# Score maxima on 64 rows of TensorE, and the projection matmuls between them in parts of four

**Profile.** The page is one execution under the profiler, slowest core; times in us unless marked ns, Lnnn a source line. Parts: engine busy times, 40 slices in busy tenths (PEclk is TensorE's granted clock), DMA queues, the critical chain, the costliest instruction groups (busy, mean ns, idle before and its releaser), DMA issues.

```text
span 1379.7 us, 22142 instructions
## 1 busy us (share of the span) xinstructions
PE 1238.0 (90%) x8447; PEld 567.3 (41%) x8448; DVE 856.9 (62%) x1174; ACT 419.1 (30%) x564; POOL 305.9 (22%) x220
## 2 busy tenths in 40 slices
PE   6888888695989999999999999898887899999996
PEld 2233333131433333354445544453333455555552
DVE  7476666142334555543488755638787888878886
ACT  2455555211123121113101012144440343424331
POOL 2011110000100243354555645555610000000000
PEclk9999999898999999999999999999999899999998
DMA  8688884999580787752122221122110565546452
GB/s 312 251 267 286 265 287 147 356 360 380 175 320 17 270 290 262 256 140 51 17 46 32 32 63 2 3 21 22 21 28 24 213 208 191 181 157 214 153 180 75
DMA packets 64779, 226.70 MB, mean 164 GB/s; under 512 B 31208, under 2 KB 36072, under 8 KB 48470
## 3 DMA queue, kind: packets, MB, share of 16 engines
q1 hardware_dynamic: 34872, 157.71, 33.3%
q0 software_dynamic: 25184, 53.10, 15.2%
q10 hardware_dynamic: 4638, 14.69, 3.0%
HBM read 201.56 MB, written 62.56 MB: 191 GB/s over the span
## 4 chain that ended last, share of the span: by engine, by line
PE 67%; DMA 11%; DVE 10%; issue 7%; ACT 3%; ACTq 1%; DVEq 1%; SPq 0%
PE PS L1648 21%; PE PS L1551 8%; PE PS L1623 7%; PE PS L1882 4%; DMA R<-in_basis_s 4%; PE PS L1774 4%; PE PS L1869 4%; PE PS L1487 4%; PE PS L1899 3%; DMA w_d<-W 3%; DVE R L1107 3%; PE PS L1505 2%; PE PS L1795 2%; PE PS L1888 2%; DVE R L1072 2%
## 5 line engine op out<-in xcount | busy, mean ns | idle before, releaser
L723 POOL DMA_INDIRECT bias_d<-R x160 | 268.2, 1676 | 352.1 <-DMA bias_d<-R 228.3
L1648 PE MATMUL PS<-R 128*128 128x512 f16 x1300 | 299.7, 384 | 11.5 <-DMA R<-sup_d 9.9
L1648 PEld LDWEIGHTS PS<-R 128*128 128x128 f16 x1300 | 121.6, 98 | 196.8 <-issue 63.7
L1551 PE MATMUL PS<-R,XX 125*128 125x512 f16 (+2 forms) x612 | 129.4, 344 | 25.8 <-DVE R L837 16.5
L1451 ACT ACTIVATE R<-PS 128x1024 f32<-128x1024 f32 (+1 forms) x100 | 100.4, 1005 | 166.5 <-PE PS L1869 166.5
L1623 PE MATMUL PS<-W,XX 128*128 128x512 f16 x600 | 136.9, 387 | 8.3 <-DVE R L911 7.2
L1072 DVE CUSTOM_DVE_ANT_0 R<-PS,R 128x1250 f16<-128x1250 f32 x80 | 116.8, 1460 | 39.0 <-PE PS L1814 37.1
L1107 DVE SCALAR_TENSOR_TENSOR R<-R,W 128x1024 f32<-128x1024 f32 (+1 forms) x68 | 133.2, 1984 | 8.2 <-ACT R L1451 8.2
L837 DVE TENSOR_SCALAR R<-W,R 125x1250 f16<-125x1250 f16 x160 | 89.5, 605 | 45.4 <-PE PS L1551 41.6
L1882 PE MATMUL PS<-R 128*32 128x256 f32 (+1 forms) x1600 | 105.9, 383 | 5.1 <-DVE R L1107 4.4
L1869 PE MATMUL PS<-R 128*128 128x256 f16 (+3 forms) x800 | 107.6, 277 | 1.0 <-ACT R L1451 0.6
(11 more groups left out here) (215 smaller groups left out, 1430.5 us busy)
## 6 DMA issues: line engine op xcount, KB each, us to landing
bias_d<-bias_d POOLq DMA_DIRECT2D x39, 1280.0 KB, 10.6
R<-in_basis_s SPq DMA_DIRECT2D x48, 1024.0 KB, 6.5
W<-bias_d SPq DMA_DIRECT2D x27, 1024.0 KB, 4.9
R<-bias_d SPq DMA_DIRECT2D x13, 1024.0 KB, 4.9
W<-in_basis_s SPq DMA_DIRECT2D x12, 1024.0 KB, 7.9
R<-key_d SPq DMA_DIRECT2D x20, 500.0 KB, 4.0
R<-R SPq DMA_DIRECT2D x120, 80.0 KB, 6.5
W<-bias_d SPq DMA_DIRECT2D x7, 904.0 KB, 4.5
```

What stands on the lines that cost most here:

```text
L723: pool.indirect_dma_start(bias_d, bass.IndirectOffsetOnAxis(ap=idx[:, c:c + 1], axis=0), attr[:, c, :], None, bounds_check=DUMP + GC * P - ...
L1551: ins = T.matmul(mm_out(3 * (j % 2) + b, p1 - p0), own[0:EC, bass.ds(c, 1), :, :].rearrange("p c m w -> p (c m w)"), hots(p0, p1), start=f ...
L1648: ins = T.matmul(mm_out(4 + i % 2, D), lhs, rhs, start=n == 0, stop=n == len(terms) - 1)
```

**Old kernel.**

- median of 3 runs: 1380.4 us (1379.77 to 1380.53)
- profiled execution, its own time / its span: 1381.43 us / 1379.7 us
- PE (TensorE matmul) busy: 1238.0 us, 90% of the span
- PEld (weight load) busy: 567.3 us, 41%
- DVE (VectorE) busy: 856.9 us, 62%
- ACT (ScalarE) busy: 419.1 us, 30%
- POOL (GpSimd) busy: 305.9 us, 22%
- granted TensorE clock, mean: 0.972 of full

**Task.**

```python
q = (x @ Wq + bq).reshape(n, H, DK)
k = (x @ Wk + bk).reshape(n, H, DK)
v = (x @ Wv + bv).reshape(n, H, DK)
logits = jnp.einsum('ehd,ehd->eh', q[rows] * scale, k[cols]) + att_bias
row_max = jax.ops.segment_max(logits, rows, num_segments=n)
p = jnp.exp(logits - row_max[rows])
denom = jax.ops.segment_sum(p, rows, num_segments=n)
att = p / denom[rows]
y = jax.ops.segment_sum(att[:, :, None] * v[cols], rows, num_segments=n)
out = y.reshape(n, H * DK) @ Wo + bo
x = _layernorm(x + out, axis=-1)
```

**Modification.** A score for the maxima is now the product of the high parts alone, over 64 rows. The three column pieces of a step take turns between the partitions 0 to 63 and 64 to 127: for the latter a copy of the high keys (`KHD`) lies beside the copy of the high queries, so one more DMA per pair of heads is issued, and the copy of the queries is issued earlier, after the queries' groups. The projection groups are issued in three parts of four matmuls, one part behind nearly every step (two parts where the pieces are narrow), and the subtraction of the high part follows two steps after the last part. `values(1)`, which stood ahead of the first step, goes in among the steps; `values(0)` is issued before the wait for the mask. The steps now wait for the high parts only, and the second pass waits for the remainders.

```diff
--- before.py
+++ after.py
@@ -267,6 +267,7 @@
 
         QHH = halves(r2, 0, P)
         QL = halves(r2, 1, DK + 1)
+        KHD = halves(r2, 1, P)[DK:P]
         KHL = halves(r3, 0, P)
         KH = halves(r3, 1, DK + 1)
         half = NT * NN // 2
@@ -394,6 +395,7 @@
         ql_done = sem("ql_done")
         qkl_made = sem("qkl_made")
         qk_copied = sem("qk_copied")
+        k_copied = sem("k_copied")
         v_done = sem("v_done")
         v_made = sem("v_made")
         mt_done = sem("mt_done")
@@ -449,21 +451,30 @@
         NORMS = {0: 0, 2: 1, 3: 2}
         ZBATCH = 8
 
-        def follow(o_, t):
-
-            todo = []
-            if o_ < FT - 1 and t in (1, 4, 6, 9, 11, 14):
-                todo.append(("q", 6 * (o_ + 1) + (1, 4, 6, 9, 11, 14).index(t)))
-            if o_ < FT - 1 and t == 17:
-                todo.append(("v", 2 + o_))
-            if o_ == FT - 1 and t % 3 == 1 and t < 15:
-                todo.append(("v", FT + 1 + t // 3))
-            if o_ == 2 and t == 3:
-                todo.append(("m", 0))
-            return todo
-
-        turns = [("q", g) for g in range(6)] + [("v", 0), ("v", 1)]
-        turns += [w for o_ in range(FT) for t in range(2 * NT) for w in follow(o_, t)] + [("m", 1)]
+        def portions(o_, t):
+
+            if o_ < FT - 1 and t < 16:
+                piece, at = 3 * (t // 8) + min(t % 8 // 3, 2), t % 8
+                part = [at % 3] if at < 6 else [0, 1] if at == 6 else [2]
+                return [("q", 6 * (o_ + 1) + piece, n) for n in part]
+            if o_ < FT - 1 and t < 19:
+                return [("v", 1 + o_, t - 16)]
+            if o_ == 2 and t == 19:
+                return [("m", 0, 2)]
+            if o_ == FT - 1 and t < 18:
+                return [("v", FT + t // 3, t % 3)]
+            return []
+
+        def finished(o_, t):
+
+            return [(kind, g) for kind, g, n in portions(o_, t) if n == 2]
+
+        def lessened(o_, t):
+
+            return [6 * (o_ + 1) + n for n, at in enumerate((4, 7, 9, 12, 15, 17)) if at == t and o_ < FT - 1]
+
+        turns = [("q", g) for g in range(6)] + [("v", 0)]
+        turns += [w for o_ in range(FT) for t in range(2 * NT) for w in finished(o_, t)] + [("m", 1)]
         turn_bank = [6, 7, 4, 5] + [6 + s % 2 for s in range(4, len(turns))]
 
         def BANK_OF(kind, g):
@@ -612,9 +623,11 @@
             def heads_copied(o_):
 
                 hs = slice(2 * o_, 2 * o_ + 2)
+                sp.wait_ge(qkh_made, 6 * o_ + 3)
+                sp.dma_start(QHH[DK:P, hs, :], QHH[0:DK, hs, :]).then_inc(qk_copied, 16)
                 sp.wait_ge(qkh_made, 6 * o_ + 6)
-                sp.dma_start(QHH[DK:P, hs, :], QHH[0:DK, hs, :]).then_inc(qk_copied, 16)
-                sp.dma_start(KH[0:DK, hs, :], KHL[0:DK, hs, :]).then_inc(qk_copied, 16)
+                sp.dma_start(KHD[:, hs, :], KHL[0:DK, hs, :]).then_inc(qk_copied, 16)
+                sp.dma_start(KH[0:DK, hs, :], KHL[0:DK, hs, :]).then_inc(k_copied, 16)
 
             def max_row(q):
 
@@ -631,10 +644,9 @@
                 sp.dma_start(BR[t % NB][:, 0:n], bias_d[0:DUMP, :].rearrange("(c r) h -> c (r h)", r=NN)[
                     j * P:(j + 1) * P, 2 * rb * BW:2 * rb * BW + n]).then_inc(bias_rd[t % NB], 16)
 
-            for o_ in range(FT - 1):
+            for o_ in range(FT):
                 heads_copied(o_)
             max_row(0)
-            heads_copied(FT - 1)
             sp.wait_ge(q_done, 2 * FT * 3)
             sp.dma_start(Wo.rearrange("p t n -> p (t n)"), a["Wo"]).then_inc(wo_in, 16)
             sp.wait_ge(v_made, NT)
@@ -1092,7 +1104,7 @@
                     if o_ == 2 and t == 0:
                         max_kept(0)
                     row_max(o_ * 2 * NT + t)
-                    if o_ == 2 and t == 3:
+                    if o_ == FT - 1 and t == 1:
                         max_turned(0)
             max_kept(1)
             max_turned(1)
@@ -1419,19 +1431,16 @@
                 high_part(g + 1)
                 low_part(g)
             low_part(5)
-            act.wait_ge(nmask_made, NT)
             value(0)
-            value(1)
             for o_ in range(FT):
                 for t in range(2 * NT):
-                    for kind, g in follow(o_, t):
+                    for g in lessened(o_, t):
+                        low_part(g)
+                    for kind, g in finished(o_, t):
                         if kind == "q":
                             high_part(g)
                         elif kind == "v":
                             value(g)
-                    for kind, g in follow(o_, t - 2):
-                        if kind == "q":
-                            low_part(g)
 
             act.wait_ge(s_used, NT * HEADS)
             def y_kept(rb, q):
@@ -1764,16 +1773,23 @@
                     else:
                         pe.wait_ge(mx_made, n + 1)
 
-            def queries_keys(g):
+            def queries_keys(g, n):
 
                 o_, which, p_ = g // 6, g // 3 % 2, g % 3
                 lo, hi = PIECES[p_]
-                turn_free("q", g)
-                for n, (p, q) in enumerate(THREE):
-                    for f in range(FT):
-                        ins = T.matmul(mm_out(BANK_OF("q", g), hi - lo), W16[:, 1 + which, q, f, o_ * P:(o_ + 1) * P],
-                                       XT16[:, p, f, lo:hi], start=n == 0 and f == 0, stop=n == 2 and f == FT - 1)
-                ins.then_inc(q_done, 1)
+                p, q = THREE[n]
+                if n == 0:
+                    turn_free("q", g)
+                for f in range(FT):
+                    ins = T.matmul(mm_out(BANK_OF("q", g), hi - lo), W16[:, 1 + which, q, f, o_ * P:(o_ + 1) * P],
+                                   XT16[:, p, f, lo:hi], start=n == 0 and f == 0, stop=n == 2 and f == FT - 1)
+                if n == 2:
+                    ins.then_inc(q_done, 1)
+
+            def queries_keys_whole(g):
+
+                for n in range(3):
+                    queries_keys(g, n)
 
             def less_high(g):
 
@@ -1786,16 +1802,18 @@
                                    skip_group_check=True)
                 ins.then_inc(ql_done, 1)
 
-            def values(i):
-
-                turn_free("v", i)
+            def values(i, n):
+
                 bank = BANK_OF("v", i)
-                for m, (p, q) in enumerate(THREE):
-                    for f in range(FT):
-                        T.matmul(mm_out(bank, D), XT16[:, p, f, i * P:(i + 1) * P], W16[:, 0, q, f, :],
-                                 start=m == 0 and f == 0, stop=False)
-                bias, one = bias_at(4)
-                T.matmul(mm_out(bank, D), one, bias, start=False, stop=True).then_inc(v_done, 1)
+                p, q = THREE[n]
+                if n == 0:
+                    turn_free("v", i)
+                for f in range(FT):
+                    T.matmul(mm_out(bank, D), XT16[:, p, f, i * P:(i + 1) * P], W16[:, 0, q, f, :],
+                             start=n == 0 and f == 0, stop=False)
+                if n == 2:
+                    bias, one = bias_at(4)
+                    T.matmul(mm_out(bank, D), one, bias, start=False, stop=True).then_inc(v_done, 1)
 
             def neighbours(i):
 
@@ -1810,9 +1828,12 @@
                 h, i = divmod(idx, NT)
                 if idx >= 2:
                     pe.wait_ge(s_used, idx - 1)
+                cols = slice(i * P, (i + 1) * P)
+                upper = (QHH[0:DK, h, cols], KHL[0:DK, h, :])
+                lower = (QHH[DK:P, h, cols], KHD[:, h, :])
                 for b, (lo, hi) in enumerate(REAL):
-                    ins = T.matmul(mm_out(3 * (idx % 2) + b, hi - lo), QHH[:, h, i * P:(i + 1) * P],
-                                   KHL[:, h, lo:hi], start=True, stop=True)
+                    queries, keys = lower if (idx + b) % 2 else upper
+                    ins = T.matmul(mm_out(3 * (idx % 2) + b, hi - lo), queries, keys[:, lo:hi], start=True, stop=True)
                 ins.then_inc(s_done, 1)
 
             def max_turned(q):
@@ -1821,35 +1842,34 @@
                 T.transpose(mm_out(BANK_OF("m", q), P, NT * 4), mxk[:, q, :], ident[:, :]).then_inc(mxt_done, 1)
 
             pe.wait_ge(negative_made, 1)
-            queries_keys(0)
+            queries_keys_whole(0)
             neighbours(0)
-            queries_keys(1)
+            queries_keys_whole(1)
             neighbours(1)
-            queries_keys(2)
+            queries_keys_whole(2)
             for g in range(6):
                 less_high(g)
                 neighbours(g + 2)
                 if g in (0, 2, 3):
-                    queries_keys(3 + (0, 2, 3).index(g))
+                    queries_keys_whole(3 + (0, 2, 3).index(g))
             for i in range(8, NT):
                 neighbours(i)
             pe.wait_ge(w16_made, 6)
+            for n in range(3):
+                values(0, n)
             pe.wait_ge(nmask_made, NT)
-            values(0)
-            values(1)
```

(15 more changed lines are left out.)

**Forecast.** The prediction took the pass for the maxima as bound by VectorE's steps plus holes waiting for scores. It summed 30.1 - 3 + 3.8 = 30.9 us, less about 1 us, to 1350.5 us, range 1346.0 to 1357.5.

**After the run.** Change in run time: -2.3%.

The kernel takes 1347.95 us after the change (median of 4 runs, 1346.75 to 1349.65) against 1380.41 us before: a ratio of 0.9767, with a 95% interval of 0.975 to 0.9784, or 32.5 us less.

The account below looks back on a forecast made before the run.

Parts of the forecast that it names:

- VectorE's steps bound the pass, plus the holes: Pass for the maxima: bound by VectorE at about 1.5 us a step plus waits for scores; 80 steps need 119.8 us.
- The holes go, less 3 us: Pass for the maxima: nearly all 30.1 us of waits go, less about 3 us for low clock, subtractions or late copies.
- The first maximum comes earlier by 3.2 us of a values group and 0.6 us of the mask's wait: Start of the pass: one values group and its bias matmul save about 3.2 us, values issued before the mask some 0.6.
- The 64 rows matter little: Scores in the pass: 64 rows matter little, since TensorE is no longer the limit; no size given.
- About 1 us goes, as the bias table's first load waits for the last values: Off the gain: about 1 us lost, as the bias table's first load waits for the last values, which end late.
- The way to a slower kernel: Half-array matmuls lower the clock for most of the pass; TensorE binds, 80 steps take 240 us, about 1470 us; slower 0.03.

**Why the prediction was right.**

The main cause of the 32.5 us is that TensorE's projection groups no longer stand whole ahead of the scores that VectorE waits for. In parts of four they fit behind the scores inside a step of VectorE, and VectorE's waits within the pass for the maxima fell from 30.1 us to 0.4. With the groups in parts and the scores on 128 rows as before, the pass was already 26.5 us shorter, of 29.0 in all; with the 64-row scores alone and the groups whole it was 3.4 us shorter, and the time stayed the same (1381.0 us, ratio 0.9986).
Some of the waits before were TensorE's clock: two of them, 2.70 and 3.13 us long, lie behind groups that ran in part at the lower clock, where groups of the same kind at the full clock left 1.02 and 1.44 us. That makes about 3.4 of the 30.1 us, an estimate from these four figures.

Point by point:

- **VectorE's steps bound the pass, plus the holes.** It was put at 1.50 us a step, 119.8 us for 80 without a hole. The pass measured 120.8 us, and plain steps 1.50 us as before. Right.
- **The holes go, less 3 us** for a low clock, for subtractions that meet a wide part, or for late copies: 27.1 us. The traces gave 29.04, so this term was 1.1 us, of which 0.4 are waits, and too cautious by 2. The granted clock fell only at the end of the pass (0.75 from 1040 us on), and TensorE waited for a copy once, 1.2 us at 982 us, with no wait of VectorE behind it. A step with a subtraction and a wide part does ask TensorE for more than VectorE's 1.50, here 929.14 - 927.42 = 1.72 us, but VectorE did not wait, since scores are made one step in reserve:

```profile
927.42 0.48 PE L1836 MATMUL PS<-R 64*128 64x512 f16 x3
927.84 0.40 PE L1800 MATMUL PS<-R 64*64 64x512 f16 x2
...
929.14 0.48 PE L1836 MATMUL PS<-R 64*128 64x512 f16 x3
```

  The reserve is small: with 128-row scores such steps, with the values' bias matmul behind them, cost 2.6 us of waits.
- **The first maximum comes earlier by 3.2 us of a values group and 0.6 us of the mask's wait**, 3.8 in all. It was 4.34 us from the last transposes on. With the group put back alone the gap grew by 3.0 us. The values that were put ahead of the wait for the mask start 0.57 us behind the start of the last transposes instead of 1.69, which is 1.12, and the paired scores give 0.2 more. Right in kind, 0.5 us too small: the group was put 0.2 too high, the wait for the mask 0.5 too low, and the paired scores at nothing.
- **The 64 rows matter little.** The sum did not need them: with parts in place they gave 2.5 to 2.7 us of the pass, in both measurements. But the reason, that TensorE is no longer the limit, missed how near it stands. With all pieces on one row half the pass was 12.5 us longer, and this was not foreseen. A step with a wide part asks TensorE for these times, read from one start to the next:

| scores | until the part starts | the part, until the next scores | together | VectorE's step |
|---|---|---|---|---|
| 128 rows | 0.53 | 0.87 | 1.40 | 1.50 |
| 64 rows, two halves | 0.42 | 0.97 | 1.39 | 1.50 |
| 64 rows, one half | 0.63 | 0.97 | 1.60 | 1.50 |

  Two pieces that run side by side save 0.21 us, which is one matmul of 512 columns at the pace of the groups (2.59 us for twelve). Going to 64 rows and back costs 0.1 us each way: 0.63 against 0.53, and 0.97 against 0.87. In a plain step the saving and the two changes cancel. The gain of the halves shows at the subtractions, which are matmuls over 64 rows and 64 columns. There the way out of the scores costs 0.1 us with 128-row scores too (0.62 us from the scores to the subtraction, against 0.53 to a part), while from the 64-row scores it is 0.42, as to a part. So a step with a narrow subtraction and a wide part took 1.72 us with 128-row scores and 1.61 with the halves. The values' bias matmul, over 2 rows, is like it: 0.96 us from the last part to it, against 0.87 to 128-row scores.
  The Trainium skill, TensorEngine Tiling (Array Packing), Key Properties, says that changing the tiling mode drains TensorE and that different tiles work in parallel. The traces agree with both: 0.1 us at each change between 128 and 64 rows, and 0.42 us for three pieces on two halves against 0.63 on one.
- **About 1 us goes, as the bias table's first load waits for the last values.** Behind the pass the kernel lost 1.40 us, so the size was near. The place was wrong. The first product with the table waited for ScalarE, as before the change, and not for its load; the load that came late was the third. Its line of VectorE's waits, before and after, behind the pass:

```profile
DVE R L1107 <- DMA R<-bias_d: 1.1, 1, 1.1
```

```profile
DVE R L1119 <- DMA R<-bias_d: 3.0, 1, 3.0
```

  SyncE's queue shows why, before and then after:

```profile
1068.22 0.81 SPq L631 DMA_DIRECT2D W<-bias_d  x2
1078.42 0.29 SPq L622 DMA_DIRECT2D max_d<-R  x1
1079.69 0.68 SPq L624 DMA_DIRECT2D R<-max_d  x1
```

```profile
1039.79 0.81 SPq L644 DMA_DIRECT2D W<-bias_d  x2
1044.42 0.30 SPq L635 DMA_DIRECT2D max_d<-R  x1
1047.36 0.65 SPq L637 DMA_DIRECT2D R<-max_d  x1
1048.05 0.46 SPq L644 DMA_DIRECT2D R<-bias_d  x1
```

  The last values end late in the pass, so the two loads of 1 MB are issued 4.6 us ahead of the store of the row maxima instead of 10.2. SyncE waits for that store, 2.94 us from its issue to the next instead of 1.27, and only then issues the third load, on which VectorE later waits. In all six traces with groups in parts this time is 2.75 to 3.34 us, in the two with whole groups 1.26 and 1.27. That the loads in flight slow the store is read from these times; it was not tried apart, and neither was how much of the 1.40 us it makes: VectorE's waits for loads of the bias table grew from 1.1 to 4.0 us behind the pass, and its waits for ScalarE fell from 11.4 to 8.7.
- **The way to a slower kernel**, a clock at its lower level because only half the array works, did not come. The mean granted clock was 0.977 against 0.972 before, and 0.99 against 0.96 in the pass. With whole groups and 64-row scores it was 0.94 in the pass; whether that comes from the half array or from TensorE's longer pauses is not shown.

The terms that missed added up on the same side: 2 us of holes, 0.5 of the start, and 0.6 ahead of the pass, less 0.4 behind it, are 2.7 us, and 1347.95 lies 2.6 under 1350.5. That the sum closes so well is in part luck: the 0.6 us ahead of the pass come from no edit, and that stretch varied from 917.16 to 924.28 us between the traces.

**What to carry to other kernels.**

Where filler work stands on the engine that feeds a paced consumer, read three numbers: the consumer's step, the feed, and the longest piece of filler. With one feed in reserve, a piece makes a hole when the feed ahead of it, the piece and the feed behind it together take longer than two steps of the consumer: here 0.54, 3.00 and 0.85 us (scores, values group with its bias, scores until the maximum starts) against 3.00, a hole of 1.4 us each time. Cut to fit, it costs nothing until feed and filler together pass the step for more than a step or two: 1.39 us against 1.50 here. Matmuls on half the rows pay only if two of them can run side by side and if the changes to the full array are few; on one half alone, among full-array matmuls, they made the pass 10.0 us longer than matmuls over all rows did (133.34 against 123.35 us).
When a producer at the end of a pass is moved later, look at what its semaphore releases on the DMA queue, and what stands behind that in the same queue.

**What the runs showed of the hardware.**

The granted clock of TensorE was steadier in the pass with the filler spread out. The same stretch before and after (window in us; busy us and instructions of PE, PEld, DVE, ACT and POOL; then the clock, the DMA share and GB/s):

```profile
964.00:984.00 20.00, 17.72 (x86) 8.04 (x84) 14.73 (x21) 8.63 (x14) 14.55 (x7) 0.92 0.13 2
```

```profile
964.00:984.00 20.00, 18.21 (x100) 6.07 (x100) 19.55 (x28) 9.87 (x18) 13.24 (x7) 1.00 0.36 52
```

This is the stretch with the lowest clock of five before (0.99, 0.92, 1.00, 1.00 and 0.96 from 944 to 1040 us). What came ahead of it, and the group that it slowed:

```profile
962.01 0.69 PE L1814 MATMUL PS<-R 128*128 128x512 f16 x3 [1.23 <-DVE R L1072]
...
963.42 1.04 PE L1814 MATMUL PS<-R 128*128 128x512 f16 x3 [0.72 <-DVE R L1072]
...
964.25 4.15 PE L1774 MATMUL PS<-XX,W 128*128 128x512 f16 x12
...
968.23 1.22 PE L1814 MATMUL PS<-R 128*128 128x512 f16 x6
...
969.07 1.46 DVE L1072 CUSTOM_DVE_ANT_0 R<-PS,R 128x1250 f16<-128x1250 f32 x1 [2.70 <-PE PS L1814]
```

TensorE had waited 1.23 us ahead of the scores at 962.01 and 0.72 us ahead of those at 963.42. The next group of twelve took 3.98 us until the scores behind it, where another took 2.59 (941.97 to 944.56). The granted clock was 0.50 from 964 to 967 us, which is 1.2 GHz, and 0.97 in the us behind that. The group at 1039.52 us, behind the same two pauses (1.58 and 0.72 us), took 3.99 us. After the change, all five stretches from 944 to 1040 us show 1.00, and so they do with 64-row scores on one half and with 128-row scores. So with the filler spread out, half of the array at work did not lower the clock; where the filler was missing for three steps (the second values group put back ahead), it fell to 0.50 with 64-row scores. That the pauses bring the clock down is read from these three places; it was not tried apart.
